# An attention block with four key tiles per value batch, one key-sum part per pair, and the residual added on GpSimd

**Profile.** One profiled execution on the slowest core, in us unless ns is written; L12 is line 12 of the kernel. 1 busy time (PEld: TensorE's weight loads), 2 busy tenths in 40 slices (PEclk: granted clock), 3 DMA queues, 4 the chain that ended last, 5 costly groups with the idle time before them and its releaser, 6 DMA issues.

```text
span 3829.4 us, 70040 instructions
## 1 busy us (share of the span) xinstructions
PE 3684.0 (96%) x25900; PEld 1580.9 (41%) x25900; DVE 1879.4 (49%) x2252; ACT 1821.5 (48%) x2257; POOL 2601.5 (68%) x1279
## 2 busy tenths in 40 slices
PE   1999999999999999999999999999999999999997
PEld 1444444444344344444444344444444444444442
DVE  7555544544544544544544544444544544454441
ACT  1355445444444444444554444444454554454443
POOL 1477776776776776766767767776777677676664
PEclk9999999999999999999999999999999999999998
DMA  2000111111111111111111111111111111111012
GB/s 89 15 18 27 37 45 32 37 41 37 37 40 37 38 39 39 37 33 45 37 32 45 38 32 45 37 32 46 37 32 41 42 32 41 42 32 34 26 26 72
DMA packets 181603, 145.95 MB, mean 38 GB/s; under 512 B 121056, under 2 KB 121312, under 8 KB 181216
## 3 DMA queue, kind: packets, MB, share of 16 engines
q1 hardware_dynamic: 181216, 140.99, 12.4%
HBM read 106.05 MB, written 34.08 MB: 37 GB/s over the span
## 4 chain that ended last, share of the span: by engine, by line
PE 89%; DVE 3%; ACT 3%; issue 2%; POOL 2%; DMA 1%; SPq 0%; DVEq 0%; POOLq 0%; ACTq 0%
PE pv L477 21%; PE side L396 9%; PE side L398 8%; PE side L397 8%; PE maxes L443 7%; PE score L459 5%; PE score L465 5%; PE score L461 5%; PE score L463 5%; PE side L408 3%; PE maxes L486 3%; PE side L410 3%; PE side L409 3%; ACT q_hi L600 1%; POOL key_sums_all L939 1%
## 5 line engine op out<-in xcount | busy, mean ns | idle before, releaser
L939 POOL TENSOR_TENSOR key_sums_all<-key_sums_all,prob_all 128x1024 f32<-128x1024 f32 x768 | 1809.9, 2357 | 824.4 <-ACT prob_all L624 787.0
L837 DVE TENSOR_REDUCE neg_max<-maxes 128x2 f32<-128x1024 f32 x1018 | 1247.0, 1225 | 995.0 <-PE maxes L443 992.1
L624 ACT ACTIVATE prob_all<-score,exp_bias 128x1024 f32<-128x1024 f32 x1024 | 1084.5, 1111 | 1045.8 <-PE score L465 1045.7
L477 PE MATMUL pv<-prob_all,v 128*64 128x512 f32 x4096 | 986.9, 603 | 4.1 <-ACT o_raw L629 4.1
L936 POOL TENSOR_TENSOR key_sums_all<-prob_all 128x1024 f32<-128x1024 f32 x128 | 301.2, 2353 | 316.0 <-ACT prob_all L624 316.0
L477 PEld LDWEIGHTS pv<-prob_all,v 128*64 128x64 f32 x4096 | 259.9, 136 | 464.1 <-issue 445.8
L443 PE MATMUL maxes<-k_hi,q_hi 64*128 64x512 f16 x2036 | 403.4, 392 | 40.6 <-DVE g_mean L720 23.7
L459 PE MATMUL score<-q_hi,k_hi 64*128 64x512 f16 x2048 | 390.9, 377 | 0.1
L463 PE MATMUL score<-q_hi,k_lo 64*128 64x512 f16 x2048 | 390.9, 377 | 0.0
L461 PE MATMUL score<-q_lo,k_hi 64*128 64x512 f16 x2048 | 390.9, 377 | 0.0
L465 PE MATMUL score<-m_rows,m_weights 64*128 64x512 f16 x2048 | 390.8, 377 | 0.0
(11 more groups left out here) (113 smaller groups left out, 3821.0 us busy)
## 6 DMA issues: line engine op xcount, KB each, us to landing
denom<-inverse_sums SPq DMA_DIRECT2D x256, 128.0 KB, 3.0
x_res<-in_x SPq DMA_DIRECT2D x128, 256.0 KB, 3.2
out_y<-y_tile SPq DMA_DIRECT2D x128, 256.0 KB, 2.8
x_norm<-in_x SPq DMA_DIRECT2D x58, 512.0 KB, 3.5
m_rows<-neg_cols SPq DMA_DIRECT2D x256, 1.0 KB, 2.0
z_cols<-z_rows SPq DMA_DIRECT2D x256, 2.0 KB, 2.0
prob_all<-in_L_conv_qkv_w SPq DMA_DIRECT2D x3, 1024.0 KB, 12.3
o_hi<-in_x SPq DMA_DIRECT2D x4, 512.0 KB, 5.2
```

The lines of the kernel that those rows point to most:

```text
L477: mm = pe.matmul(pv[D * h : D * h + D, :], v[par][:, kt, D * h : D * h + D], prob[u % SLOTS][:, h, :], start=(kt == 0), stop=(kt == LT - 1))
L624: act.activation(prob[u % SLOTS], score[u % 2][:], ACT.Exp, bias=exp_bias[:, 0:1], scale=SCALE).then_inc(s_exp, 1)
L837: dve.tensor_reduce(neg_max[qh][:, :, j, kh], bank[:], AX_X, ALU.max, negate=True).then_inc(s_maxed, 1)
L939: pool.tensor_tensor(acc, acc, prob[u % SLOTS], ALU.add).then_inc(s_pool, 1)
```

**Old kernel.**

- median of 3 runs: 3831.5 us (3830.36 to 3832.78)
- profiled execution: 3831.18 us, span 3829.4 us
- granted TensorE clock, mean: 0.995 of full speed
- TensorE matmul busy: 3684.0 us, 96% of the span
- GpSimd busy: 2601.5 us, 68%
- VectorE busy: 1879.4 us, 49%
- ScalarE busy: 1821.5 us, 48%
- chain that ended last, by engine: PE 89%, DVE 3%, ACT 3%, issue 2%, POOL 2%, DMA 1%

**Reference program.**

```python
h = group_norm(x, norm_w, norm_b)                       # 32 groups
qkv = jnp.einsum('oc,bcl->bol', qkv_w, h.reshape(B, C, L)) + qkv_b[None, :, None]
...
scale = hd ** (-0.5)
attn = jax.nn.softmax(jnp.einsum('bnqd,bnkd->bnqk', q, k) * scale, axis=-1)
h = jnp.einsum('bnqk,bnkd->bnqd', attn, v)
...
h = jnp.einsum('oc,bcl->bol', proj_w, h) + proj_b[None, :, None]
return h.reshape(B, C, H, W) + x
```

**Change tried.** Probabilities times values runs for four key tiles at a time, in the even blocks only. The side products come in the order K1, V0, Q0, V1, Q1, O0, K0, O1, so that K and Q lie in even blocks. The key sums of both halves of the queries are totalled once a step, by four matmuls into 32 partitions each, and go through DRAM together; the buffers for key sums and raw outputs are doubled. An output projection is read by ScalarE with its scale and bias, and GpSimd adds x to it, where ScalarE added the bias to x and VectorE did the rest. VectorE copies the group mean ahead of the low half of the side product, and the group's spread goes to block 4.

```diff
+        key_sums_all = sb("key_sums_all", [P, 4, 2, HALF])
+        key_sums = [[key_sums_all[:, 2 * par + i] for i in range(2)] for par in range(2)]
+        z_rows = sb("z_rows", [P, HALF])
+        z_cols = sb("z_cols", [P, 4, QT])
+        z_inv = sb("z_inv", [P, 4, QT])
         denom = [sb(f"denom{i}", [P, HALF]) for i in range(2)]
-        o_raw = [sb(f"o_raw{i}", [P, HALF]) for i in range(2)]
+        o_raw = [[sb(f"o_raw{par}{i}", [P, HALF]) for i in range(2)] for par in range(2)]
...
-        ones = sb("ones", [P, D])
+        ones = sb("ones", [P, 32])
...
         def side_groups(t):
             k = t.k if t.loop is None else PAIRS
-            groups = [(t + 1, g) for g in (K1, Q0, Q1, V0, V1)] if t.loop is not None or k < T - 1 else [None] * 5
-            groups.append((t + 2, K0) if t.loop is not None or k < T - 2 else None)
-            return groups + ([(t - PAIRS, O0), (t - PAIRS, O1)] if k >= PAIRS else [None, None])
+            qkv = t.loop is not None or k < T - 1
+            ahead = t.loop is not None or k < T - 2
+            proj = k >= PAIRS
+            return [(t + 1, K1) if qkv else None, (t + 1, V0) if qkv else None,
+                    (t + 1, Q0) if qkv else None, (t + 1, V1) if qkv else None,
+                    (t + 1, Q1) if qkv else None, (t - PAIRS, O0) if proj else None,
+                    (t + 2, K0) if ahead else None, (t - PAIRS, O1) if proj else None]
...
+            def sum_columns(t):
+                wait_passed(s_zrow, t.at(1, 1))
+                for row in range(4):
+                    sp.dma_start(z_cols[:, row, :], z_rows[ROW * row : ROW * row + 1, :]).then_inc(s_zcols, 16)
+            def denominators(t):
+                wait_passed(s_zinv, t.at(1, 1))
+                wait_passed(s_denom, t.at(64, 64))
+                sp.dma_start(inverse_sums.rearrange("h (p j) -> p h j", j=QT), z_inv[:]).then_inc(s_zdram, 16)
+                wait_passed(s_omul, t.at(2, 2))
+                wait_passed(s_zdram, t.at(16, 32))
+                for row in range(4):
+                    qh, h = divmod(row, 2)
+                    sp.dma_start(denom[qh][D * h : D * h + D, :], inverse_sums[row : row + 1, :].to_broadcast([D, HALF])).then_inc(s_denom, 16)
...
+                    sum_columns(t - 1)
+                if before:
+                    denominators(t - 1)
                 max_rows(t, 1)
-                if before:
-                    denominators(t - 1, 1)
                 if proj:
                     load_residual(t - PAIRS)
-                sum_columns(t, 0)
                 if qkv:
                     max_rows(t + 1, 0)
-                denominators(t, 0)
                 if proj:
                     store(t - PAIRS)
...
-            def key_totals(t, qh, maxes_before):
+            def key_totals(t, par, maxes_before):
                 pe.wait_ge(s_maxed, maxes_before)
-                pe.wait_ge(s_pool, t.at(14, 7 * qh + 14))
-                for h in range(2):
-                    mm = pe.matmul(maxes[D * h : D * h + D, 0, :], ones[:], key_sums[qh][:, h, :], start=True, stop=True)
+                pe.wait_ge(s_pool, t.at(14, 21))
+                for row in range(4):
+                    qh, h = divmod(row, 2)
+                    mm = pe.matmul(maxes[ROW * row : ROW * row + ROW, 0, :], ones[:], key_sums[par][qh][:, h, :], start=True, stop=True)
                 mm.then_inc(s_z, 1)
...
-                        if b == 2 and before:
-                            pe.wait_ge(s_zrow, t.at(2))
+                        if b == 1 and before:
+                            pe.wait_ge(s_zrow, t.at(1))
                         if b == 3:
                             pe.wait_ge(s_qkhi, t.at(4, 4 + 3))
                         if b == 3 and norm:
                             pe.wait_ge(s_dve, (t + AHEAD).at(3, 1))
-                        if b == 4 and norm:
+                        if b == 5 and norm:
                             pe.wait_ge(s_vareps, (t + AHEAD).at(1, 1))
-                        if b == 6:
-                            pe.wait_ge(s_zrow, t.at(2, 1))
                         if b == 7:
                             pe.wait_ge(s_qkhi, t.at(4, 4 + 4))
                         max_tile(n, of_max[0], of_max[1], of_max[2])
...
-                    if norm and b in (2, 3):
+                    if norm and b in (2, 4):
                         pe.wait_ge(s_maxed, n + 2)
                         if b == 2:
                             group_product(t + AHEAD)
                         else:
                             group_spread(t + AHEAD)
-                    if b == 1 and before:
-                        key_totals(t - 1, 1, n + 2)
-                    if b == 5:
-                        key_totals(t, 0, n + 2 if measured else t.at(2 * LT, 2 * LT))
-                    if b > 0:
-                        values(t, par, u - 2)
-                        values(t, par, u - 1)
-                    elif before:
-                        values(t - 1, 1 - par, 2 * LT - 2)
-                        values(t - 1, 1 - par, 2 * LT - 1)
+                    if b == 0 and before:
+                        key_totals(t - 1, 1 - par, n + 2)
+                    if b % 2 == 0 and (b > 0 or before):
+                        for back in (4, 3, 2, 1):
+                            if b > 0:
+                                values(t, par, u - back)
+                            else:
+                                values(t - 1, 1 - par, 2 * LT - back)
...
-            def biased_residual(o, qh):
-                act.wait_ge(s_res[qh], o.at(16, 16))
-                act.sem_inc(s_passed["act"], 1)
+            def projected(use, o, qh, bank=side[:]):
                 r = 3 * CT + o.k % CT
-                act.activation(x_res[qh][:], x_res[qh][:], ACT.Identity, bias=bias[:, r : r + 1]).then_inc(s_resid, 1)
+                act.wait_ge(s_side_full, use + 1)
+                act.wait_ge(s_out[qh], o.at(16, 16))
+                act.activation(y_tile[qh][:], bank, ACT.Identity, bias=bias[:, r : r + 1], scale=row_scale[:, r : r + 1]).then_inc(s_yproj, 1)
...
             def output(t, qh):
                 act.wait_ge(s_pv, t.at(2 * LT, SLOTS + LT * (qh + 1)))
-                act.wait_ge(s_olo, t.at(2, qh + 1))
-                act.activation(o_raw[qh][:], pv[:], ACT.Copy).then_inc(s_oraw, 1)
-            def total_rows(t, qh):
-                act.wait_ge(s_z, t.at(2, qh + 3))
-                act.wait_ge(s_zcols[qh], t.at(32, 32))
-                act.activation(z_rows[qh][:], maxes[:, 0, :], ACT.Copy).then_inc(s_zrow, 1)
+                if t.loop is not None or t.k > 0:
+                    act.wait_ge(s_olo, t.at(2, qh - 1))
+                act.activation(o_raw[t.k % 2][qh][:], pv[:], ACT.Copy).then_inc(s_oraw, 1)
+            def total_rows(t):
+                act.wait_ge(s_z, t.at(1, 3))
+                act.wait_ge(s_zcols, t.at(64, 64))
+                act.activation(z_rows[:], maxes[:, 0, :], ACT.Copy).then_inc(s_zrow, 1)
...
-                    if b < 6 and side_groups(t)[b]:
-                        side_out(side_number(t, b), *side_groups(t)[b])
+                    if side_groups(t)[b]:
+                        target, group = side_groups(t)[b]
+                        if group >= O0:
+                            projected(side_number(t, b), target, group - O0)
+                        else:
+                            side_out(side_number(t, b), target, group)
                     if b == 0 and before:
+                        total_rows(t - 1)
+                    if b == 3 and before:
                         output_high(t - 1, 0)
-                    if b == 1 and before:
-                        total_rows(t - 1, 1)
-                    if b == 4 and before:
                         output_high(t - 1, 1)
-                    if b == 5:
-                        total_rows(t, 0)
-                    if b in (4, 5) and proj:
-                        biased_residual(t - PAIRS, b - 4)
                     if b == 6 and norm:
...
-                        if e == 0 and b == 3 and before:
-                            inverses(t - 1, 1)
-                        if e == 0 and b == 7:
-                            inverses(t, 0)
+                    if b == 1 and before:
+                        inverses(t - 1)
                     if b == 2:
                         max_columns(t, 1)
                     if b == 6 and qkv:
                         max_columns(t + 1, 0)
+                    if norm and b == 2:
+                        spreads(t + AHEAD)
+                    if norm and b == 4:
+                        variance(t + AHEAD)
                     if norm and b == 1:
                         statistics(t + AHEAD, [x_norm[:]])
-                    if side_groups(t)[b] and side_groups(t)[b][1] not in (V0, V1):
-                        target, group = side_groups(t)[b]
-                        if group >= O0:
```

(170 more changed lines are left out.)

**Estimate beforehand.** The prediction took TensorE to bound the steps where the change acts. From 3831.5 us, less 38 (value batches), 55 (key totals) and 24 (group mean), plus 5 (last step), it gave about 3719 us, range 3695 to 3775.

**Outcome.** New time over old: 0.9719, so faster.

The kernel took 3724.7 us (median; 3722.5 to 3725.6), against 3832.2 us for the kernel before, timed beside it: a ratio of 0.9719, 95% interval 0.9707 to 0.9732, or some 107 us less. The profiled execution has a span of 3722.8 us, 106.6 less than before.

A forecast was written before the change was run, and what follows sets the result against it.

The forecast's parts named there:

- merging the batches of values: In TensorE's probabilities times values: half of 512 batches vanish, each saving 0.15 us, 256 times, 38 us.
- the key totals: In each of 64 steps, four overlapping 32-column matmuls make one part of 0.86 us replace two: 55 us saved, about 70%.
- the group mean's wait: TensorE's wait of 0.5 us for VectorE's copy of the mean, 48 times, should go: 24 us saved.
- 5 at the end: Last step: both query halves' divisions and low halves follow each other, the add follows the projection; some 5 us added.
- two more adds a step: On GpSimd: two more adds of 1.27 us a step, about 163 us, against some 1,228 us of idle time.
- the fear that the single part of totals waits for the last key sums in each step: GpSimd late: 1.5 us wait in 64 steps, with totals not overlapping, would give 3870 us; chance of slower 0.06.

**Why the prediction was right, and where its terms missed.**

The forecast was a sum: 38 us from merging the batches of values, 55 from the key totals, 24 from the group mean's wait, less 5 at the end, 3719 us from 3831.5. The kernel took 3724.7, a ratio of 0.9719 (0.9707 to 0.9732), so the direction and the size were right. The sum was 5.7 us off although single terms missed by 4 to 18 us; that these misses nearly cancelled is luck.

**The main cause.** TensorE hardly paused in mid-run before (its matmuls were busy for 96% of the span) and hardly does now, so what it no longer does, or no longer waits for, comes off the time one for one. The kernel got faster because TensorE's step of mid-run got shorter, from 57.64 to 55.58 us. Of these 2.06 us, 0.71 are the key totals, 0.59 the merged batches and 0.56 the group mean's wait, each by a run of its own (below). The other 0.20 are two gaps that the trace of the kernel before shows and that of the kernel after does not: 0.14 in front of the second tile of maxima in block 6, where VectorE came late to the tile before, behind a low half of K and a normalisation of 2.12 us, and 0.06 behind the group's spread. The prediction did not have them, and which part of the change removed them was not tried.

**Merging the values: the price was right.** The step was that a batch of float32 matmuls among float16 ones costs 0.15 us besides its products. Two batches took 2 x 1.87 us, one of four key tiles takes 3.59. With the values put back to two key tiles a block, a step grew by 0.59 us, 38 us in 64 steps, as forecast.

**Merging the values: a cost that the prediction left out.** It never asked what the odd blocks hold in the first four steps, which have no output projection. There, nothing is left between two tiles of maxima, and TensorE waits 3.44 us a step for VectorE to empty the bank, 13.8 us in all. That is the larger part of why the kernel with the values put back to two key tiles a block (3746.9 us) lost only 20 us, and not 38: its first four steps took 10.6 us less, and not 2.4 more. Another 4 us are five steps of mid-run that are longer in the kernel after and not in that one, for a cause that the traces do not name.

**Key totals: right in kind, a little too large.** The step was that four matmuls into 32 columns would run at once as two into 64 do, and cost 0.86 us instead of twice that. They do run at once: the totals of both halves take 0.99 us. With the same matmuls 64 columns wide, two at a time, they took 1.76 us, and the kernel took 3772.5 us, a ratio of 0.9839, 46 us more than the kernel after. (In that kernel the totals of the second half overwrite those of the first.) So the term was 46 us, not 55: four at once took 0.99 us where two took 0.91, and the batch behind them is no longer 0.05 us shorter, as each batch behind totals was before, 0.13 us a step together. The Trainium skill, page "TensorE: Matmul & The Clock Gate", section "Measured speedup vs the span model", gives 2.38 times for three column tiles of 32 at 512 columns. No run here has three tiles; between four tiles and two the trace shows a factor of 1.76 / 0.99 = 1.8, on float32.

**The group mean: too small, and gained twice over.** The term took the 48 waits of 0.5 us that the trace lists under the copy of the mean. The wait occurs in all 58 steps that have a group product (the list has the other ten under "issue"), and from start to start it costs 0.56 us: 32 us. The early copy alone in the kernel before took a step from 57.64 to 57.08 and the time to a ratio of 0.9912, 34 us less. But in the kernel after, the copy put back to its late place took 3726.3 us, a ratio of 0.9717, no change: the batch of 3.59 us behind the group product ends 1.2 us after even the late copy. The prediction named both reasons for the wait to go; either is enough, so the two gains don't add, and the early copy is worth nothing in the kernel as it now is.

**GpSimd: right in mid-run, too cheap at the end.** Its two more adds a step fit into idle time (128 of them at 1.27 us, as priced), and the fear that the single part of totals waits for the last key sums in each step did not come true: TensorE waited for them once, 4.8 us, in the last step. There TensorE has little to do, and the chain runs through GpSimd for the last 38 us before the totals. The prediction allowed 5 us for the last step: the division and low half of the second half of the queries, and the residual adds. Behind the last key totals the kernel takes 9.3 us longer than before (50.2 us against 40.9). The division and low half of the second half are 3.1 of these and the projections with their residual adds 2.7, near what was allowed; the other 3.5 the prediction left out: the key sums of both halves make the trip through DRAM together, four rows in place of two, in 12.5 us where it took 9.0. So what follows the last group product, 9.9 us shorter up to the last key totals, fell by only 0.6. These are readings of the two traces; no run put one of the three back alone.

**What to carry to other kernels.**

When one engine runs without gaps, price a change by start-to-start distances on that engine: a batch of float32 matmuls among float16 ones costs 0.15 us here besides its products, and having fewer batches saves it. Then walk through the first and last turns of the pipeline, where some of the work that separates a writer from its reader is missing: what hides a wait in mid-run may not be there. And when two parts of a change remove the same wait, count it once, and put each back alone to see which is needed.

**What the runs showed of the hardware.**

In the waits at the end of the run TensorE's clock falls. The stretch of the waits in the kernel after and that in the kernel before (its length in us; the busy time of PE, PE's weight loads, DVE, ACT and POOL; then the granted clock as a share of full speed, the DMA share, GB/s):

```profile
3666.00:3697.00 31.00, 7.51 (x22) 2.27 (x23) 0.25 (x1) 2.57 (x5) 10.35 (x7) 0.56 0.14 43
```

```profile
3784.00:3805.00 21.00, 8.78 (x32) 2.86 (x33) 0.95 (x2) 3.57 (x6) 7.17 (x6) 0.67 0.17 51
```

The mean clock is 0.56 in the one, where TensorE was busy for 7.5 of 31 us, and 0.67 in the other, where it was busy for 8.8 of 21; the levels are 1.2 and 2.4 GHz, so most of both stretches ran at the lower. In the 2.1 us of the key totals behind the 4.8 us of waiting (3670.6 to 3672.7) the granted clock was 0.50, and they lasted 1.97 us in the chain, against 1.06 in mid-run. So this wait cost 0.9 us more than its own length.
